# Two float32r parts instead of three bf16 parts for the results of the 64-expert stage

## The diff under test

`y_part` has two parts in float32r, and `spread` is float32r; a bf16 part takes half the bytes of a float32r part. The first part is written by ScalarE from bank 7 in float32r; VectorE writes the remainder in float32r in one instruction. ScalarE's second copy and VectorE's second subtraction go, and so does the buffer `y_left`. `combine` has 6 matmuls a tile where it had 9, and `down` waits for the second part.

```diff
-        y_part = [[R2[:, 4608 + 768 * j + 256 * c:4864 + 768 * j + 256 * c].bitcast(bf16) for c in range(3)] for j in range(2)]
-        y_left = R2[:, 6144:6656]
-        spread = [R2[:, 6656 + N // 2 * j:6656 + N // 2 * (j + 1)].bitcast(bf16) for j in range(NSM)]
+        y_part = [[RESULTS[:, D * (2 * j + c):D * (2 * j + c) + D] for c in range(2)] for j in range(2)]
+        spread = [SPREAD[:, N * j:N * j + N] for j in range(NSM)]
...
             def down(i):
                 pe.wait_ge(S("hT8_ready"), i + 1)
                 if i >= 1:
-                    pe.wait_ge(S("y_left_ready"), i)
+                    pe.wait_ge(S("y_low_ready"), i)
...
             def combine_last():
...
-                for c, part in enumerate(("y_high_ready", "y_mid_ready", "y_low_ready")):
+                for c, part in enumerate(("y_high_ready", "y_low_ready")):
...
             def combine(i):
                 pe.wait_ge(S("spread_ready"), i + 1)
                 pe.wait_ge(S("y_low_ready"), i + 1)
                 for t in range(NT):
-                    for c in range(3):
+                    for c in range(2):
                         last = pe.matmul(pb[t][:, :], spread[i % NSM][:, P * t:P * t + P], y_part[i % 2][c], start=(i == 0 and c == 0), stop=False, skip_group_check=True)
                 last.then_inc(S("combined"), 1)
...
                 act_.activation(y_part[i % 2][0], pb[7][:, :], ACT.Copy, scale=slot_f[:, 2 * i + 1:2 * i + 2]).then_inc(S("y_high_ready"), 1)
-                act_.wait_ge(S("y_left_ready"), i + 1)
-                act_.activation(y_part[i % 2][1], y_left, ACT.Copy).then_inc(S("y_mid_ready"), 1)
...
             def split_result(i):
                 dve.wait_ge(S("y_high_ready"), i + 1)
-                if i >= 1:
-                    dve.wait_ge(S("y_low_ready"), i)
-                stt(y_left, pb[7][:, :], slot_f[:, 2 * i + 1:2 * i + 2], y_part[i % 2][0], ALU.mult, ALU.subtract).then_inc(S("y_left_ready"), 1)
-                dve.wait_ge(S("y_mid_ready"), i + 1)
-                tt(y_part[i % 2][2], y_left, y_part[i % 2][1], ALU.subtract).then_inc(S("y_low_ready"), 1)
+                stt(y_part[i % 2][1], pb[7][:, :], slot_f[:, 2 * i + 1:2 * i + 2], y_part[i % 2][0].bitcast(f32), ALU.mult, ALU.subtract).then_inc(S("y_low_ready"), 1)
```

More of the change, by code:

```diff
@@ L51 @@
 f16 = mybir.dt.float16
+f32r = mybir.dt.float32r
 i32 = mybir.dt.int32
@@ L88, in build @@
         pick_out = nc.dram_tensor("pick_out", (N * K3, D), f32, kind="Internal").ap()
-        R1 = sb("R1", 18432)
-        R2 = sb("R2", 18688)
+        with nc.sbuf_tensor("R1", [P, 18432], f32) as R1:
+            pass
+        sb("R1_before_spread", 17280)
+        SPREAD = sb("R1_spread", NSM * N, f32r)
+        with nc.sbuf_tensor("R2", [P, 18688], f32) as R2:
+            pass
+        sb("R2_before_results", 4608)
+        RESULTS = sb("R2_results", 4 * D, f32r)
+        sb("R2_after_results", 18688 - 4608 - 4 * D)
         WK = R1[:, 15360:18432]
@@ L871, in combine_last @@
                 pe.wait_ge(S("spread_ready"), NTILE)
-                for c, part in enumerate(("y_high_ready", "y_mid_ready", "y_low_ready")):
+                for c, part in enumerate(("y_high_ready", "y_low_ready")):
                     pe.wait_ge(S(part), NTILE)
                     for t in range(NT):
-                        last = pe.matmul(pb[t][:, :], spread[i % NSM][:, P * t:P * t + P], y_part[i % 2][c], start=False, stop=(c == 2), skip_group_check=True)
-                        if c == 2:
+                        last = pe.matmul(pb[t][:, :], spread[i % NSM][:, P * t:P * t + P], y_part[i % 2][c], start=False, stop=(c == 1), skip_group_check=True)
+                        if c == 1:
                             last.then_inc(S("combined"), 1)
```

## The computation

```python
def _moe_forward(x, gate_w, gate_b, w1, w3, w2):      # DIM 512, MOE_DIM 256, E 64, K 8
    x2 = x.reshape(-1, DIM)
    w, idx = _gate(x2, gate_w, gate_b)                # 8 experts and 8 weights for each node
    ...
    h = jax.nn.silu(jnp.einsum('ecd,edm->ecm', xb, w1)) * jnp.einsum('ecd,edm->ecm', xb, w3)
    yb = jnp.einsum('ecm,emd->ecd', h, w2)
    y = yb.at[flat_e, pos].get(mode='fill', fill_value=0.0) * w.reshape(-1)[:, None]
    return y.reshape(T, K, DIM).sum(1).reshape(shape)
```

## Baseline

| | before |
|---|---|
| median of 3 executions | 835.51 us (830.76 to 835.66) |
| profiled execution: span of its records | 832.2 us (no time of its own is recorded beside it) |
| TensorE (PE) busy in the span | 651.6 us, 78% |
| VectorE (DVE) / ScalarE (ACT) busy | 524.8 us, 63% / 274.0 us, 33% |
| DMA, whole span | 208.10 MB, 250 GB/s |
| chain of waits, by engine | PE 59%, DVE 15%, DMA 9% |
| chain of waits, lines of the stage | `up` (L846) 12%, `combine` (L884) 7%, `down` (L866) 6% |

### One profiled run, no edit

How to read it: one execution, slowest core, us unless ns; L and a number is a source line. 1 busy time by engine, 2 the same in 40 slices (tenths; PEclk the granted TensorE clock), 3 DMA queues, 4 the chain that set the end, 5 groups by cost and what they waited for, 6 DMA issues and landing times.

```text
span 832.2 us, 9774 instructions
## 1 busy us (share of the span) xinstructions
PE 651.6 (78%) x2958; PEld 310.5 (37%) x2981; DVE 524.8 (63%) x1471; ACT 274.0 (33%) x1106; POOL 201.6 (24%) x223
## 2 busy tenths in 40 slices
PE   5972345622334929998989999989999999999997
PEld 2430112311113924455455545443434344343432
DVE  3377999989887996547473244764458745454533
ACT  2104675655661431446141010122222222222222
POOL 6047677777762000000000000011110101010100
PEclk9995556765555978999999999999999999999999
DMA  8588878788875619504000002569999999999981
GB/s 329 244 306 308 301 253 262 250 262 264 260 234 221 219 64 421 197 1 152 0 1 1 0 0 76 210 258 406 420 403 410 419 405 410 411 414 409 413 347 40
DMA packets 46648, 208.10 MB, mean 250 GB/s; under 512 B 7970, under 2 KB 12578, under 8 KB 37121
## 3 DMA queue, kind: packets, MB, share of 16 engines
q1 hardware_dynamic: 27296, 145.70, 44.1%
q0 software_dynamic: 19296, 61.75, 22.1%
HBM read 199.67 MB, written 10.31 MB: 252 GB/s over the span
## 4 chain that ended last, share of the span: by engine, by line
PE 59%; DVE 15%; DMA 9%; POOL 7%; issue 6%; ACT 2%; SPq 0%; DVEq 0%; POOLq 0%
PE bank L846 12%; PE bank L536 8%; PE bank L884 7%; PE bank L866 6%; PE bank L734 4%; PE bank L749 4%; DMA R<-tok_tab,slot_tok 3%; POOL R L447 3%; DVE R L1319 3%; POOL R L440 2%; PE bank L643 2%; PE bank L650 2%; DVE R L1323 2%; DMA score<-late,e_i 2%; PE bank L835 2%
## 5 line engine op out<-in xcount | busy, mean ns | idle before, releaser
L985 ACT ACTIVATE R<-R 128x128 f32<-128x128 f32 x384 | 113.0, 295 | 99.4 <-DVE R L1323 99.4
L584 PE MATMUL bank<-R 128*128 128x384 bf16 x144 | 49.7, 481 | 117.3 <-DVE R L1282 117.3
L846 PE MATMUL bank<-R 128*64 128x512 f32 (+1 forms) x432 | 105.9, 598 | 1.0 <-DVE R L1712 0.5
L489 POOL DMA_INDIRECT R<-tok_tab,slot_tok x33 | 33.0, 1000 | 261.7 <-DVE slot_f L1706 216.2
L536 PE MATMUL bank<-R,late 128*128 128x512 f32 x168 | 81.2, 646 | 0.7 <-DMA R<-L_Ww 0.7
L985 ACT ACTIVATION_READ_ACCUMULATOR R<-R 128x1 f32 x384 | 71.6, 187 | 0.0
L1319 DVE TENSOR_TENSOR R<-R 128x1032 f32<-128x1032 f32 x48 | 59.0, 1230 | 16.8 <-DMA R<-tab_src,e_i 9.2
L584 PEld LDWEIGHTS bank<-R 128*128 128x128 bf16 x144 | 13.4, 119 | 148.9 <-DVE R L1282 139.8
L1718 DVE TENSOR_TENSOR R<-R,bank 128x256 f32<-128x256 f32 x34 | 14.3, 420 | 86.7 <-ACT R L1098 86.7
L884 PE MATMUL bank<-R 128*128 128x512 bf16 x275 | 66.4, 380 | 2.5 <-issue 1.9
L478 POOL MEMSET R<- 128x512 f32 x3 | 1.6, 524 | 242.2 <-DVEq L1637 242.1
(11 more groups left out here) (376 smaller groups left out, 1133.8 us busy)
## 6 DMA issues: line engine op xcount, KB each, us to landing
R<-L_w SPq DMA_DIRECT2D x54, 1536.0 KB, 11.3
late<-L_w SPq DMA_DIRECT2D x18, 1536.0 KB, 10.2
R<-L_w SPq DMA_DIRECT2D x2, 3072.0 KB, 15.3
score<-R POOLq DMA_DIRECT2D x9, 512.0 KB, 12.5
R<-L_Ww SPq DMA_DIRECT2D x2, 2048.0 KB, 13.0
R<-L_W SPq DMA_DIRECT2D x4, 1024.0 KB, 9.0
R<-score SPq DMA_DIRECT2D x2, 1536.0 KB, 10.9
tab_src<-R SPq DMA_DIRECT2D x3, 516.0 KB, 2.7
```

Of the source, the lines that this page charges most:

```text
L584: last = pe.matmul(pb[s][:, 0:N], oh[:, e % 2, 0, P * s:P * s + P], oh[:, e % 2, 1, :], start=(e == 0), stop=(e == ET - 1))
L846: last = pe.matmul(pb[4 + i % 2][part, :], xeT[i % 2][:, k, part], w13[e % NWB][:, k, :], start=(k == 0), stop=(k == KD - 1), tile_positio ...
L985: act_.activation(own, own, ACT.Copy, accum_out=w_e3[:, t, h:h + 1]).then_inc(S("heads_summed"), 1)
```

## Expected

TensorE was taken to set the pace, with the DMA engines' weight stream close behind; up to 3 us of lead, about 3 us of tail and 0 to 4 us of DMA rate sum to about 6 us, so 829.5 us, range 817 to 838.

## Timing with the edit

Run time went down by 0.59%.

The changed kernel takes 830.06 us (median of 20 executions) where the kernel before, run beside it, takes 835.08 us (median of 20). The ratio is 0.9941, with a 95% interval from 0.9922 to 0.9960: about 5 us, or 0.6%, faster.

The account below looks back on a forecast made before the run.

Parts of the forecast that it names:

- Two limits close together: Stage filling the last 270 us: TensorE sets the pace, about 8.15 us a tile; DMA engines also busy throughout, 410 to 415 GB/s.
- What the combine saves: Combine on TensorE: six float32r matmuls take 1.41 us against 2.12 us for nine bf16; 34 tiles give 24 us.
- A faster TensorE runs into the weights: End of the stage: last weights land at about 808 us, so the 24 us are not expected at the end.
- The terms of the 6 us: Gains expected to remain at the end: lead over the last weights, tail and DMA rate, about 6 us in sum.
- Lead over the last weights: Before the last `up`: up to 3 us to gain until TensorE meets the landing of the last weights.
- DMA rate: Weight loads of the stage: rate rises by at most 4%, counted as 0 to 4 us.
- Tail: End of the kernel: about 3 us from three combines shorter by 0.7 us each and a shorter last split.
- The strongest way to the other side: Combine: float32r matmul at 0.43 us, 0.45 us more per tile, end about 850 us; slower by over 1% given 0.16.

## Afterwards

### Why the prediction was right

**Main cause.** The change takes 15.6 us of work from TensorE (six float32r matmuls in 1.59 us a tile where nine bf16 ones took 2.05, over 34 tiles), but the end of the stage then waits for the last expert's weights, so that only 5 us (835.08 to 830.06) reach the time. TensorE idles for 8.43 us before the last `up` (the product of the last tile with w1 and w3) of the changed kernel, until a load lands that was issued 17.6 us earlier, and that `up` then takes 1.3 us longer, as the granted clock averages 0.72 over it. With expert loads cut from 1.5 to 1.0 MB in both kernels, by leaving out w2 after the first eleven, the change was worth 15.9 us (832.91 to 817.0) and no wait for weights was left. With the loads whole, leaving out half of the changed combine gave 828.64 us, and two bf16 parts 829.38 us: faster combines that end at the same time.

**Two limits close together: right.** The prediction read a TensorE that sets the pace (59.4 of 60 us busy) and DMA engines that are just as full. The smaller loads alone left the kernel before at 0.9988 of its time (0.9963 to 1.0013), so TensorE did set the time before the change, and the last `up` followed the last weights by 2.3 us (the last load lands at 810.3 us, the `up` starts at 812.59). The prediction had put that landing at about 808 us.

**What the combine saves: too high.** The prediction gave a float32r matmul the bf16 matmul's pace of 0.236 us, so 0.71 us a tile and 24 us in all. Measured were 0.265 us a matmul (1.59 / 6), so 0.46 us a tile and 15.6 us in all. Two bf16 parts took 1.40 us a tile, 0.233 us a matmul, so the type costs about 14% in pace. Each matmul here has its own weight load, and that of the 128x128 one-hot block takes 188 ns in float32r and 98 ns in bf16. That the longer weight load makes the slower pace was not isolated by a run, nor why it is longer: f32 blocks of the same size, for the transposes, load in 141 ns. The Trainium skill ("TensorE: Matmul & The Clock Gate", section "Weight-path perf modes — Fast Weight Load (FWL) and DoubleRow") says that the fast weight load is on for 128 weights of a type other than FP32; the 188 and 98 ns agree, if float32r counts as FP32 there, which no run here shows. This was the term mis-sized most, and it did little harm, since both sizes lie above what the weights let through; only the tail, with its three combines, came out smaller for it.

**A faster TensorE runs into the weights: right.** This was the step that brought the forecast down from 24 us to 6; it showed as the wait of 8.43 us, where the kernel before had none in front of its last `up`.

**The terms of the 6 us.** From one profiled execution of each kernel:

- Lead over the last weights, put at up to 3 us: 2.3 us before, none after.
- DMA rate, put at 0 to 4 us: from 411 to 421 GB/s (windows from 600 to 780 us: 410, 412, 411 before and 422, 421, 421 after). The last weights land at 805.7 us instead of 810.3, 0.9 us of which is an earlier start of the stage, so the rate is worth about 3.8 us. The upper end of the term was the right one. The rate was higher with more loads in the queue (15.1 us from issue to landing instead of 11.0); with still more in it (19.3 us, in the kernel with half of the combine) it stayed at 421 to 422 GB/s. The Trainium skill ("DMA: Bandwidth & Descriptors", section "Specifications") gives a fabric ceiling of 435 GB/s; the runs here come to within about 3% of it.
- Tail, put at 3 us: from the last `up` to the end it was 832.2 - 812.59 = 19.6 us and is 824.3 - 805.79 = 18.5 us, a gain of 1.1 us. The shorter combines and the shorter last split were paid back in part by a slower clock: the last `up` takes 810.53 - 805.79 = 4.74 us up to the start of `down`, where it took 816.04 - 812.59 = 3.45 us. With the smaller loads, where the clock stayed up, the tail went from 829.1 - 809.62 = 19.5 to 813.7 - 795.97 = 17.7 us.

Together that is about 7 us in the two profiled executions, where the medians show 5.0 (3.3 to 6.5 by the interval) and the prediction had 6. The mechanism was right; that 830.06 us lies within 0.6 us of the forecast is partly luck, as a DMA term taken too low and a tail taken too high offset each other, and single executions differ by more than that.

**The strongest way to the other side**, a float32r matmul at 0.43 us, which would have made about 850 us, did not come about; it took 0.265.

### What to carry to other kernels

When an engine and the DMA engines are both full, ask what the bytes of the stage take at the best rate that the trace has shown, and count from the landing of the last load: a gain of the engine counts only down to there. The landing time tells early: when it is longer than a tile takes, the queue does not run empty, and a faster consumer makes it longer before it makes the kernel shorter. Here it was 11.0 us beside a tile of 8.1 us and went to 15.1; in the changed kernel with the smaller loads it was 6.6 us beside a tile of 7.7 us, and no wait for weights was left. Full DMA engines are not proof of the highest rate: here a share of 1.01 stood beside 411 GB/s before the change and beside 421 after it. A run with smaller loads in both kernels shows what the change itself is worth.

### What the runs showed of the hardware

**The last loads drain unevenly.** Windows of the changed kernel: first the last `up`, then 1 us each of the time before it (us, busy and count for PE, PEld, DVE, ACT, POOL, then the granted clock of TensorE, the DMA share, GB/s):

```profile
805.70:810.50 4.80, 4.71 (x32) 1.45 (x36) 0.00 (x0) 0.00 (x0) 0.00 (x0) 0.72 0.00 0
...
799.00:800.00 1.00, 0.00 (x0) 0.00 (x0) 0.00 (x0) 0.00 (x0) 0.00 (x0) 1.00 0.69 295
800.00:801.00 1.00, 0.00 (x0) 0.00 (x0) 0.00 (x0) 0.00 (x0) 0.00 (x0) 1.00 0.58 246
801.00:802.00 1.00, 0.00 (x0) 0.00 (x0) 0.00 (x0) 0.00 (x0) 0.00 (x0) 0.80 0.43 184
802.00:803.00 1.00, 0.00 (x0) 0.00 (x0) 0.00 (x0) 0.00 (x0) 0.00 (x0) 0.50 0.32 135
803.00:804.00 1.00, 0.00 (x0) 0.00 (x0) 0.00 (x0) 0.00 (x0) 0.00 (x0) 0.50 0.09 37
804.00:805.00 1.00, 0.00 (x0) 0.00 (x0) 0.00 (x0) 0.00 (x0) 0.00 (x0) 0.50 0.06 25
```

The rate falls for six us before the last load counts as landed. What moves in them, 922 GB/s x us or 0.92 MB, would take 2.2 us at 421 GB/s. The DMA share falls with the rate, as if some of the 16 engines ended well before others; no run took this apart. In the kernel before the fall takes two us (246 and 98 GB/s from 808 to 810).

**The wait costs more than its length.** The granted clock falls to 0.50, the 1.2 GHz level, while TensorE idles for 8.43 us before the last `up`, and averages 0.72 over that `up`, which takes 1.3 us longer than before for the same work. With the smaller loads it kept the full clock and its 3.64 us.
